# Two-layer graph network on one core: round 0 interleaved with the building of the count matrix

### What does this kernel compute?

```python
# N = 3125 nodes, 64 features, 103125 edges (both directions and self loops), sorted by dst
h = relu(layernorm(x))
# Chebyshev layer ("round 0"): deg = number of edges with this src
dis = where(deg > 0, rsqrt(max(deg, 1)), 0)
tx1 = segment_sum(-(dis[src] * dis[dst])[:, None] * h[src], dst)
x = x + relu(h @ W[0] + tx1 @ W[1] + b)
h = relu(layernorm(x))
# two message rounds ("round 1", "round 2")
for t in range(2):
    feat = concat([h[dst], h[src], edge_weight])
    a = segment_sum(feat @ W_msg[t].T + b_msg[t], dst)
    h = gru_cell(a, h, W_ih[t], W_hh[t], b_ih[t], b_hh[t])
return x + h
```

### What does the change do?

Round 0 is computed block by block between the groups of the build, from group 24 on, in pairs of blocks. For this the degrees come from the keys of the windows (`mark_ends` and 25 small matmuls) and no longer from `counts`. The normalisation is done five blocks to a group, and the rows and lanes of all windows are found in two wider steps by group 8. Fetching and summing the edge weights lie in the build too. In rounds 1 and 2, VectorE (60 pieces) and ScalarE (40 pieces) sum all of `counts` by row, and the sums are compared with the degrees; the flag is read behind the rounds, and the general path then starts again from saved data.

```diff
-STEP_GROUPS = [6, 27, 27, 27]
+STEP_GROUPS = [6, 40, 41]
+G0 = 2
+PAIRS = [range(k, min(k + G0, NB)) for k in range(0, NB, G0)]
+SUMS_FROM = 24
+UNIT_AT = [max(SUMS_FROM + u * 62 // 47, last_group_of(u // 2) + 2) for u in range(2 * (NB - 1))]
+X1_AT = [UNIT_AT[2 * t[-1] + 1] + 3 for t in PAIRS[:-1]] + [NGRP + 3]
+TURN_AT = [a + 1 for a in X1_AT[:-1]] + [X1_AT[-2] + 5]
+GAP = [2 if t < NGRP - 12 else 1 for t in TURN_AT]
+FINISH_AT = [t + 5 if t < NGRP - 12 else t + 4 for t in TURN_AT[:-1]] + [TURN_AT[-1] + 2]
+STEPS_END = FINISH_AT[-1] + 4 * GAP[-1] + 1
...
-        LN_SUM, LN_MEAN, LN_SQUARE, LN_VAR, LN_ROOT, LN_END, LN_OUT = 0, 26, 27, 53, 54, 56, 57
+        LN_PER = 5
+        LN_SUM, LN_MEAN, LN_SQUARE, LN_VAR, LN_ROOT, LN_END, LN_OUT = 1, 7, 7, 13, 13, 15, 15
+        ENDS, DEGREE = 9, 12
+        SPLIT = [18, 20]
+        HE_FETCH, HE_SUM = 25, 28
+        ACT_SUMS = [(b, 0) for b in range(NB)] + [(b, 1) for b in range(15)]
+        DVE_SUMS = [(b, 1) for b in range(15, NB)] + [(b, c) for c in (2, 3) for b in range(NB)]
+        PER_GROUP = 6
...
# VectorE, called between the groups of the build
+            def first_to_x1(n):
...
+                link(red(xh, ps_first[q][0:P, 0:m, 0:PARTS].rearrange("p b (k f) -> p b f k", k=3),
+                         AX.X, ALU.add))
+                tt(xh, xh, bc(ndis[:, gb], m), ALU.mult).then_inc(first_x1, 1)
+            def finish_pair(n, part):
...
+                if part == 0:
...
+                    link(tt(a, prod[q][:, 0:m], bias0[:, :].unsqueeze(1).broadcast_to([P, m, F]), ALU.add))
+                    link(stt(xs[:, gb, :], a, 0.0, xs[:, gb, :], ALU.max, ALU.add))
...
+                    link(red(st[:, 0, :], xs[:, gb, :], AX.X, ALU.add))
+                    stt(a, bc(st[:, 0, :], m), -1.0 / F, xs[:, gb, :], ALU.mult, ALU.add).then_inc(centred, 1)
+                elif part == 1:
+                    v.wait_ge(first_squared, n + 1)
+                    link(red(st[:, 2, :], s, AX.X, ALU.add))
+                    ts(st[:, 2, :], st[:, 2, :], 1.0 / F, EPS, ALU.mult, ALU.add).then_inc(first_var, 1)
+                elif part == 2:
+                    v.wait_ge(first_root, n + 1)
+                    link(nc.vector.reciprocal(st[:, 1, :], st[:, 3, :]))
...
+                    stt(state[:, gb, 0:F], a, 0.0, bc(st[:, 1, :], m), ALU.max, ALU.mult).then_inc(first_h, 1)
+                elif part == 3:
+                    v.wait_ge(hi_out, n + 1)
+                    tt(a, state[:, gb, 0:F], hi, ALU.subtract).then_inc(first_rest, 1)
+                else:
+                    v.wait_ge(mid_out, n + 1)
+                    tt(lo, a, mid, ALU.subtract).then_inc(first_parts, 1)
...
+                if HE_SUM <= g < HE_SUM + D * NHB:
+                    sum_weights((g - HE_SUM) // D, (g - HE_SUM) % D)
+                for n in range(NT):
+                    if g == X1_AT[n]:
+                        first_to_x1(n)
+                    for part in range(5):
+                        if g == FINISH_AT[n] + GAP[n] * part:
+                            finish_pair(n, part)
...
# VectorE, after each group of rounds 1 and 2
+                    if fast:
+                        slot = T * NG + g - 1
+                        for n in range(PER_GROUP * slot, min(PER_GROUP * (slot + 1), len(DVE_SUMS))):
+                            count_out_edges(n).then_inc(rows_counted, 1)
...
# ScalarE
+            def normalise(g):
+                if LN_SUM <= g < LN_SUM + NB // LN_PER:
+                    a.wait_ge(x_in, 16)
+                    for b in range(LN_PER * (g - LN_SUM), LN_PER * (g - LN_SUM + 1)):
...
# TensorE
-            def degrees(g):
-                pe.wait_ge(group_out, g + 1)
-                for k in range(2):
-                    last = mm(ps_deg[...], identb[:, :], counts[...], ...)
...
+            def first_half_block(k, c):
...
+                for s in range(CHUNKS[c].start, CHUNKS[c].stop):
+                    last = mm(ps_first[n % 2][:, i, 0:PARTS], counts[0:P, s, k * P:k * P + 128],
+                              parts[0][0:P, s, :], start=(s == 0), stop=(s == NB - 1), skip_group_check=True)
```

More of the change, by code:

```diff
@@ L101, in build_program @@
         g_rows = g_(NB * F, parts=P).rearrange("p (b f) -> p b f", f=F)
-        p_ = Carve(stage[:, :], STAGE_WORDS)
+        parts = [part_words[:, k, :].bitcast(BF16).rearrange("p (b f) -> p b f", f=PARTS) for k in range(2)]
+        p_ = Carve(part_words[:, 1, :], NB * PARTS // 2)
         wih_n = p_(4 * 128, parts=96).rearrange("p (t g k) -> p t g k", t=2, g=2)
@@ L108, in build_program @@
         wihT = p_(2 * 3 * F).rearrange("p (t k) -> p t k", t=2)
[L109 to L129, removed]
+        f_ = Carve(first_words[:, :], 2 * G0 * 2 * F + 2 * P + 2 * G0 * F + 3 * G0 * F + 4 * G0)
+        x1f = [f_(G0 * 2 * F, parts=P).rearrange("p (b f) -> p b f", f=2 * F) for _ in range(2)]
+        xTf = [f_(P) for _ in range(2)]
+        prod = [f_(G0 * F, parts=P).rearrange("p (b f) -> p b f", f=F) for _ in range(2)]
+        u0 = [f_(G0 * F, parts=P).rearrange("p (b f) -> p b f", f=F) for _ in range(2)]
+        sq0 = f_(G0 * F, parts=P).rearrange("p (b f) -> p b f", f=F)
+        stat0 = f_(4 * G0, parts=P).rearrange("p (k b) -> p k b", k=4)
+        junk = first_words[0:P, 0:DC // 8 + 1].bitcast(BF16)[:, 0:DC // 4]
+        b_ = Carve(build_words[:, :], 4120)
         key_k = b_(NWIN // 2, dt=BF16)
@@ L361, in _ @@
                     at["norm0"] = link.count[0]
[L362 to L366, removed]
+                if g in (ENDS, ENDS + 1):
+                    mark_ends(g - ENDS)
+                elif g == DEGREE:
+                    v.wait_ge(degrees_summed, 1)
+                    link(nc.vector.tensor_copy(deg[:, :], ps_deg))
+                    link(nc.vector.tensor_copy(state[:, :, F + 1:F + 2], deg[:, :].unsqueeze(2)))
+                    link(ts(deg_1[:, :], deg[:, :], 1.0, None, ALU.max), wait=False)
+                    link(ts(dis[:, :], deg[:, :], 1.0, None, ALU.min))
+                    at["degree"] = link.count[0]
+                elif g == LN_END + 1:
+                    v.wait_ge(root_out, 2)
+                    link(nc.vector.reciprocal(ndis[:, :], deg_1[:, :]))
+                    link(tt(dis[:, :], dis[:, :], ndis[:, :], ALU.mult))
+                    link(ts(ndis[:, :], dis[:, :], -1.0, None, ALU.mult))
+                for c in range(2):
+                    if g in (SPLIT[c], SPLIT[c] + 2, SPLIT[c] + 4):
+                        split_scaled((g - SPLIT[c]) // 2, c)
+                if HE_SUM <= g < HE_SUM + D * NHB:
[6 more added lines that the diff above has]
+                            finish_pair(n, part)
             def write_parts(to, gb, source, a):
@@ new lines, in finish_gru @@
+            def finish_gru(T, g):
+                gb, n = blocks(g), len(GROUPS[g])
+                v.wait_ge(gates_out, out_count(T, GROUPS[g][-1]))
+                a, b = ua[:, 0:n], ub[:, 0:n]
+                link(tt(a, rz[:, 0:n, 0:F], nn[:, 0:n, F:], ALU.mult))
+                tt(a, a, nn[:, 0:n, 0:F], ALU.add).then_inc(tanh_in, 1)
+                v.wait_ge(tanh_out, tanh_count(T, g))
+                link(tt(a, state[:, gb, 0:F], b, ALU.subtract))
+                link(tt(a, a, rz[:, 0:n, F:], ALU.mult))
+                return tt(state[:, gb, 0:F], a, b, ALU.add)
@@ new lines, in rounds @@
+            def rounds(T):
+                t, fast = ROUND_OF[T], T in FAST
+                for g in range(NG + 1):
+                    if g < NG:
+                        sums_to_x1(T, g)
+                    if g == 0:
+                        continue
+                    gb = blocks(g - 1)
+                    i = finish_first(T, g - 1) if t == 0 else finish_gru(T, g - 1)
+                    link(i)
+                    if t == 2:
+                        tt(xs[:, gb, :], state[:, gb, 0:F], xs[:, gb, :], ALU.add).then_inc(result_ready, 1)
+                    else:
+                        if fast:
+                            i = write_parts(T % 2, gb, state[:, gb, 0:F], ua[:, 0:len(GROUPS[g - 1])])
+                        else:
+                            i = nc.vector.tensor_copy(g_rows[:, gb, :], state[:, gb, 0:F])
+                        i.then_inc(state_ready, 1)
+                        v.wait_ge(state_ready, state_count(T, g - 1))
+                    if fast:
+                        slot = T * NG + g - 1
+                        for n in range(PER_GROUP * slot, min(PER_GROUP * (slot + 1), len(DVE_SUMS))):
+                            count_out_edges(n).then_inc(rows_counted, 1)
+                        if (T, g) == (1, NG - 3):
+                            compare_degrees()
+                        elif (T, g) == (1, NG - 2):
+                            v.wait_ge(total_summed, 1)
+                            ts(flag_i[0:1, :], ps_total, float(E), None, ALU.not_equal).then_inc(flag_made, 1)
@@ L414, in gathered_sums @@
+            for T in FAST:
+                rounds(T)
```

(204 more changed lines are left out.)

701 lines of the change are left out of this document (345 added, 356 removed).

### What does the profiler show before the change?

One profiled execution on the slowest core, in us unless ns is written; L12 is line 12 of the kernel. 1 busy time (PEld: TensorE's weight loads), 2 busy tenths in 40 slices (PEclk: granted clock), 3 DMA queues, 4 the chain that ended last, 5 costly groups with the idle time before them and its releaser, 6 DMA issues.

```text
span 409.3 us, 9127 instructions
## 1 busy us (share of the span) xinstructions
PE 346.4 (85%) x3643; PEld 288.9 (71%) x3643; DVE 250.8 (61%) x583; ACT 176.0 (43%) x519; POOL 137.7 (34%) x229
## 2 busy tenths in 40 slices
PE   0487997798779984999787768999999999999992
PEld 0354654455446552999787758999999889999982
DVE  5759998799979997227667876034324731332333
ACT  4127994699749995111111110423233312233242
POOL 2327994699648992401122102101100201100000
PEclk9999999999998999899899989999999999999998
DMA  4550000000000000100111001000000000000001
GB/s 117 134 154 11 3 2 2 2 3 2 0 2 2 2 2 0 53 2 2 51 53 53 5 3 4 2 0 2 2 2 2 0 2 2 15 14 13 3 15 33
DMA packets 18202, 7.84 MB, mean 19 GB/s; under 512 B 11900, under 2 KB 17632, under 8 KB 18154
## 3 DMA queue, kind: packets, MB, share of 16 engines
q1 hardware_dynamic: 14352, 4.26, 4.4%
q0 software_dynamic: 672, 2.14, 1.8%
q10 hardware_dynamic: 3130, 0.80, 0.9%
HBM read 5.92 MB, written 2.46 MB: 20 GB/s over the span
## 4 chain that ended last, share of the span: by engine, by line
PE 48%; DVE 41%; ACT 3%; issue 3%; POOL 2%; DMA 1%; SPq 0%; DVEq 0%; ACTq 0%
PE ps L952 28%; DVE phase L317 12%; DVE phase L319 8%; PE ps L937 5%; PE ps L938 3%; PE ps L835 2%; PE ps L923 2%; PE ps L815 2%; PE ps L820 2%; POOL stage L574 2%; DVE phase L290 2%; DVE stage L490 2%; DVE phase L282 1%; PE ps L844 1%; DVE phase L439 1%
## 5 line engine op out<-in xcount | busy, mean ns | idle before, releaser
L952 PE MATMUL ps<-phase,counts 125*128 125x192 bf16 (+1 forms) x1875 | 175.3, 250 | 5.7 <-DVE phase L400 3.3
L952 PEld LDWEIGHTS ps<-phase,counts 125*128 125x128 bf16 x1875 | 165.4, 100 | 9.6 <-DVE phase L400 3.4
L584 POOL TENSOR_SCALAR phase<-stage,phase 128x125 bf16<-128x125 bf16 x174 | 107.5, 651 | 45.1 <-PE ps L835 28.8
L665 ACT ACTIVATE counts<-ps 128x900 bf16<-128x900 f32 x87 | 79.9, 919 | 26.9 <-PE ps L835 26.0
L835 PEld LDWEIGHTS ps<-phase 128*128 128x128 bf16 x1044 | 51.8, 110 | 53.7 <-DVE phase L319 46.7
L835 PE MATMUL ps<-phase 128*128 128x75 bf16 x1044 | 64.0, 224 | 19.0 <-DVE phase L319 11.8
L726 ACT COPY phase<-ps 128x125 f32<-128x125 f32 x75 | 19.9, 265 | 129.2 <-PE ps L923 66.5
L317 DVE TENSOR_TENSOR phase<-ps,phase 128x1250 bf16<-128x1250 bf16 x87 | 69.3, 796 | 3.8 <-PE ps L835 3.3
L439 DVE TENSOR_REDUCE phase<-ps 125x256 f32<-125x768 f32 (+2 forms) x21 | 18.3, 870 | 69.1 <-PE ps L952 62.6
L565 POOL COPY phase<-state 125x272 f32<-125x272 f32 (+2 forms) x14 | 5.7, 405 | 144.4 <-PE ps L925 125.5
L319 DVE TENSOR_TENSOR phase<-ps,phase 128x900 bf16<-128x900 bf16 x87 | 53.2, 612 | 0.0
(11 more groups left out here) (128 smaller groups left out, 315.7 us busy)
## 6 DMA issues: line engine op xcount, KB each, us to landing
xs<-in_x ACTq DMA_DIRECT2D x1, 781.2 KB
out<-xs SPq DMA_DIRECT2D x5, 125.0 KB
edge_pairs<-in_dst SPq DMA_DIRECT2D x1, 402.5 KB
edge_pairs<-in_edge_weight SPq DMA_DIRECT2D x1, 402.5 KB
edge_pairs<-in_dst SPq DMA_DIRECT2D x1, 402.0 KB
edge_pairs<-in_edge_weight SPq DMA_DIRECT2D x1, 402.0 KB
phase<-phase SPq DMA_DIRECT2D x2, 196.0 KB, 3.0
counts<-in_dst SPq DMA_DIRECT2D x1, 384.0 KB
```

Source lines behind the costliest of these rows:

```text
L584: gp.tensor_scalar(hot_s[:, n % 2, w // J, 0:P, w % J], iota_s[:, 0:P, 0], key_s[:, GW * n + w:GW * n + w + 1], None, ALU.is_equal).then_i ...
L665: act(counts[:, :, GD * g:GD * (g + 1)].rearrange("p b (k n) -> p b k n", k=2), ps_win[g % 2][:, :, 0:HALF * KEYS].rearrange("p k (b n) -> ...
L952: last = mm(ps_sum[(t * NG + g) % 2][:, n, 0:width], counts[0:P, s, k * P:k * P + 128], parts[t % 2][0:P, s, 0:width], start=(s == 0 and n ...
```

### How fast was the old version?

| quantity | value |
|---|---|
| median of 3 runs | 409.73 us (409.53 to 411.17) |
| profiled execution | 411.2 us, its span 409.3 us |
| PE busy | 346.4 us (85%) |
| DVE busy | 250.8 us (61%) |
| ACT busy | 176.0 us (43%) |
| POOL busy | 137.7 us (34%) |
| chain that ended last | PE 48%, DVE 41%, ACT 3%, issue 3% |
| DVE busy between 38 and 68 us (build) | 29.28 of 30 us |
| PE busy between 280 and 345 us (rounds 1 and 2) | 63.87 of 65 us |

### What happened to the run time?

The kernel now needs 2.1% more time.

The kernel became slower: 419.19 us (417.7 to 420.43, 4 runs) against 410.35 us (4 runs), ratio 1.0214 with a 95% interval of 1.017 to 1.0258. That is slower clear of the noise; whether by as much as 2% is left open. The profiled execution took 417.7 us, its span is 415.9 us; the execution profiled before took 411.2 us with a span of 409.3 us. They were the fastest of the four after and the slowest of the four before, so the spans differ by 6.6 us where the medians differ by 8.8 us.

The account below looks back on a forecast made before the run. The prediction took VectorE to bound the build, with round 0 moved into it. Round 0's end at 257 us, 154 us remaining as before and 5 us of verification summed to 416 us; it predicted 415 us, range 399 to 430.

Parts of the forecast that it names:

- The engine that bounds the build takes up round 0's work, so little of the 97 us is won: Build: VectorE bounds it and also gets round 0's VectorE work, though round 0's 97 us go as a separate stage.
- VectorE's sum of 203 us from 33 us on: Build with round 0: VectorE's summed work from 33 us, so round 0 can't end before 236 us.
- the comparisons of all 87 groups: Build, VectorE: 87 groups at 1.25 us each, 109 us of the 203 us.
- 16 us of marks, picks and keys: Build, VectorE: row marks, picks and keys, about 16 us of the 203 us.
- 50 us for the pairs: Round 0 in the build, VectorE: thirteen pairs, each some eleven operations and one reduction, 4 us each.
- weight sums (15 us): Build, VectorE: sums of edge weights, formerly in round 0, 15 us of the 203 us.
- splitting, marking and degrees (13 us: Build, VectorE: splitting, marking and degrees, 13 us of the 203 us.
- 23 us of stalls: Build with round 0: 15 us from ScalarE's normalising passes, 4 us round trips between engines, 4 us last three pairs.
- Round 0 ends near 257 us, no earlier than before: End of round 0 inside the build: near 257 us, against near 255 us before the change.
- TensorE's added sums stay under VectorE: Build with round 0: TensorE's 50 added half blocks of 1.06 us stay below VectorE's time.
- The verification costs 5 us, as full groups hold six sums and the short ones do not: Sixty VectorE reductions, six to a group: 12.4 us groups hold them, short groups ending round 1 do not; 5 us lost.
- the estimate of 0.87 us: Verification: time of one VectorE reduction of 783 elements, about 0.87 us.

### Why was the prediction right on the whole and wrong in two of its terms?

The forecast was slower, 415 us in a range of 399 to 430, and 419.19 us were measured. The main cause of the measured outcome is the verification: VectorE's 60 reductions over `counts` in rounds 1 and 2. With them left out the kernel took 405.5 us, a ratio of 0.985 to the kernel before; with only the 24 at the end of round 1 left out (behind its fourth to seventh group) it took 405.9 us. Both kernels also leave out the comparison of the sums with the degrees, but so does the one without ScalarE's 40 sums, and that took 418.5 us. In the two profiled executions moving round 0 into the build wins 9 us, and the verification makes round 1 longer by 15 us. By the medians, which lie 8.8 us apart, the win is nearer 7 us (an estimate, 15.5 less 8.8). Kernels with the same build reached group 24 at 96.7 to 99.1 us, so one execution can be 2 us off.

- **The engine that bounds the build takes up round 0's work, so little of the 97 us is won.** Little was won: of 79 us that the removed stage gave, the build took 70 back. The reason given holds behind group 36, where VectorE is busy 96.7 of 99 us and the stretch grew by 29 us. It does not hold for the rest. Up to group 24 the build grew by 38 us, and the last 33 us of that stretch have ScalarE as their busiest engine; from group 24 to 36 it is GpSimd, busy 25.1 of 27.2 us.
- **VectorE's sum of 203 us from 33 us on.** Too large: its busy time between 33 and 246.6 us is 178 us. The sum counted the comparisons of all 87 groups, of which five were done by 33 us (6 us). It counted 16 us of marks, picks and keys where about 8 were left, and 50 us for the pairs where 46 were measured. The terms for weight sums (15 us) and for splitting, marking and degrees (13 us, measured about 14) were good. The rest is overlap: the records of that stretch add up to 202 us, and they make 178 us of busy time, as many begin before the one ahead has ended.
- **23 us of stalls.** Too small: VectorE was idle for 35 of 213.6 us. The cause given for 15 of them, that the three normalising passes of ScalarE set the pace of the first 25 groups, was wrong for two of the three: without these two passes the time was 418.5 us and group 24 came no earlier. The third pass is on the chain of waits, and then the nine gathers of GpSimd, which the sum did not hold at all.
- **Round 0 ends near 257 us, no earlier than before.** This step failed. It ended at 246.6 us, 9 us earlier than before, as VectorE's work was 25 us less than summed and its stalls 12 us more. The terms of the forecast add up to 259 us and not to 257.
- **TensorE's added sums stay under VectorE.** Right: TensorE is busy 78 of 99 us there.
- **The verification costs 5 us, as full groups hold six sums and the short ones do not.** The mechanism was right and was shown: 36 sums in full groups cost next to nothing. The size was a third of what was measured: round 1 grew by 15 us, and leaving the sums out gave 13.7. At the end of round 1 the 24 sums are 21 us of work, and VectorE had been idle for 15 us of that stretch. Had they filled all of that, they would have cost 6 us, near the 5 that were forecast. But 9 us of it stayed idle, mostly in waits for TensorE and ScalarE between the steps of one group, so the sums cost 15 us.

The two large errors, 10 us too many for round 0 and about 10 us too few for the verification, cancelled. The forecast's sum, 416 us, is one of times in the profile, whose span came to 415.9 us; that they meet is luck, and says less for the model than it seems to.

On the duration of one row sum the estimate of 0.87 us was fair: 0.89 us in a row of six on the chain, 0.96 us as recorded. The Trainium skill's page "VectorE: DVE Perf Modes", section "The perf-mode tier table (the rule you actually need)", lists `tensor_reduce` at 1x for bf16 as for fp32, in SBUF and PSUM. The traces agree: 783 bf16 elements from SBUF took 960 ns, and 768 fp32 elements from PSUM 957 ns in the kernel before.

### What carries over to other kernels?

Work that is put on an idle engine between steps of a pipeline is free only as long as one turn of that engine's loop, round trips included, stays below the bounding engine's step: here TensorE's step was 12.2 us, a turn with six sums (12.29 us) was as good as free, and one with seven (13.15 us) cost 1 us in each group. Measure the slack at the shortest steps and at the change of stages, not as a mean: VectorE was idle for 48 us of round 1, was given 37 us of sums there, and the round still grew by 15, since a part of the idle time is waiting inside a turn and was not filled by work placed behind it. When a large stage is moved under another one, sum up the receiving engine, and go stretch by stretch, since another engine may bound each (here ScalarE, GpSimd and VectorE in turn).

### What did the runs show of the hardware?

- One indirect gather of 128 rows cost GpSimd a record of 1.05 us, and a group with one gather in it took 2.6 us. Its two one-hot comparisons (1.4 us together) and the gather add up to 2.5 us, so nothing of it overlapped. In the chain of waits of the kernel after:

```profile
105.94 1.26 POOL build_words L705 x2
...
107.34 0.24 POOL counts L723
...
107.67 0.73 issue
108.40 1.39 POOL build_words L705 x2
```

- TensorE's granted clock was 0.55 between 63 and 97 us, near the lower of its two levels (0.5 is 1.2 GHz, 1 is 2.4 GHz), where the kernel before had 0.99 in its build. TensorE was busy 19.7 of 33.4 us there, and in the 20 us ahead, at 0.75, it was busy 10.2 us. Twelve window products took 1.18 us on the chain in place of 0.65. In round 1 the clock fell to 0.50 behind a wait of 5.7 us for VectorE's row sums, and the transposes and dense products at 319 us took 2.2 us on the chain in place of the 1.2 us at 307 us. What the clock costs in all was not tried by itself; between 33 and 110 us TensorE waited 26 us for VectorE's comparisons anyway.
- A ScalarE sum by `accum_out` over 783 elements took 0.87 us. Leaving out all 40, which stand between copies that TensorE waits for, gave 0.7 us, less than the runs differ; that holds while VectorE's sums are the longer wait.
